# Exponential behind the transpose, adapters chosen on VectorE, softplus on ScalarE, tables loaded by hand, and a new order of the work

**Trace summary.** The page is one execution under the profiler, slowest core; times in us unless marked ns, Lnnn a source line. Parts: engine busy times, 40 slices in busy tenths (PEclk is TensorE's granted clock), DMA queues, the critical chain, the costliest instruction groups (busy, mean ns, idle before and its releaser), DMA issues.

```text
span 123.9 us, 3408 instructions; the slowest of 8 cores (123.1 to 123.9 us)
## 1 busy us (share of the span) xinstructions
PE 115.1 (93%) x1224; PEld 103.8 (84%) x1226; DVE 90.4 (73%) x325; ACT 74.8 (60%) x197; POOL 61.0 (49%) x74
## 2 busy tenths in 40 slices
PE   6999985999999999999999999999999999999930
PEld 6889974789999999999998999998787887996710
DVE  0177897988982784666579988787999978571891
ACT  4025099934634599564816596768589998816510
POOL 7025082348029008727959992974456764010150
PEclk9999999999999999999999999999999999999997
DMA  1889899987699782000000000000000000000002
GB/s 21 214 249 262 178 325 277 285 297 207 243 227 244 230 272 83 0 0 0 0 5 3 5 0 0 0 0 8 0 3 5 0 0 5 0 5 0 0 0 85
DMA packets 10160, 11.59 MB, mean 94 GB/s; under 512 B 1360, under 2 KB 6800, under 8 KB 10016
## 3 DMA queue, kind: packets, MB, share of 16 engines
q1 hardware_dynamic: 10000, 11.34, 31.5%
q10 hardware_dynamic: 144, 0.03, 0.1%
HBM read 11.11 MB, written 0.26 MB: 92 GB/s over the span
## 4 chain that ended last, share of the span: by engine, by line
PE 75%; DMA 8%; DVE 7%; SPq 3%; POOL 3%; issue 2%; DVEq 0%; POOLq 0%
PE bank L1107 22%; DMA x<-in_x 8%; PE bank L1207 6%; PE bank L1093 5%; PE bank L1094 5%; PE bank L1095 5%; PE bank L1221 4%; PE bank L1197 3%; PE bank L1276 3%; PE bank L1287 2%; PE bank L1155 2%; PE bank L1176 2%; PE bank L1228 1%; PE bank L1177 1%; PE bank L958 1%
## 5 line engine op out<-in xcount | busy, mean ns | idle before, releaser
L877 ACT ACTIVATE hid<-bank,cols 128x128 f32<-128x128 f32 (+1 forms) x96 | 30.1, 412 | 18.5 <-PE bank L1095 10.1
L1107 PE MATMUL bank<-w_in,hid 128*128 128x128 f32 x256 | 31.5, 276 | 0.0
L1107 PEld LDWEIGHTS bank<-w_in,hid 128*128 128x128 f32 x256 | 29.9, 192 | 0.7 <-issue 0.5
L387 POOL TENSOR_TENSOR rstd<-var_eps,minus_half 128x1 f32<-128x1 f32 (+1 forms) x17 | 13.0, 764 | 32.8 <-DVE var_eps L532 26.4
L405 POOL TENSOR_TENSOR bias<-bias,mask_f 128x512 f32<-128x512 f32 x16 | 20.3, 1294 | 5.5 <-DVE mask_f L675 5.5
L431 POOL TENSOR_TENSOR w_in<-w_in,mx 128x512 f32<-128x512 f32 x16 | 16.5, 1043 | 6.4 <-DVE mx L751 6.4
L1093 PE MATMUL bank<-hs_hi,w_parts 128*128 128x128 bf16 (+1 forms) x86 | 18.0, 238 | 0.4 <-DVE w_parts L646 0.4
L1095 PE MATMUL bank<-hs_lo,w_parts 128*128 128x128 bf16 (+1 forms) x86 | 18.0, 238 | 0.0
L1094 PE MATMUL bank<-hs_hi,w_parts 128*128 128x128 bf16 (+1 forms) x86 | 18.0, 238 | 0.0
L659 DVE SCALAR_TENSOR_TENSOR x<-bank,gate,x 128x128 f32<-128x128 f32 x32 | 10.4, 347 | 6.6 <-PE bank L1107 5.9
L896 ACT ACTIVATE w_in<-w_in 128x512 f32<-128x512 f32 x16 | 9.6, 628 | 2.4 <-POOL w_in L431 2.4
(11 more groups left out here) (223 smaller groups left out, 221.5 us busy)
## 6 DMA issues: line engine op xcount, KB each, us to landing
w_in<-in_w SPq DMA_DIRECT2D x7, 512.0 KB, 9.9
mats<-in_later_mats SPq DMA_DIRECT2D x1, 1552.0 KB, 13.3
w_in<-in_w SPq DMA_DIRECT2D x2, 256.0 KB, 4.5
x<-in_x SPq DMA_DIRECT2D x2, 128.0 KB, 7.0
rows<-in_rows SPq DMA_DIRECT2D x1, 256.0 KB, 9.8
out<-w_parts SPq DMA_DIRECT2D x4, 64.0 KB, 1.6
mats<-in_style_mats SPq DMA_DIRECT2D x1, 224.0 KB, 3.9
mats<-in_first_mats SPq DMA_DIRECT2D x1, 164.0 KB, 3.6
```

The source lines that it names most:

```text
L387: pool.tensor_tensor(rstd[k][:, at], var_eps[k][:, at], minus_half[:, at], ALU.pow).then_inc(s[f"rstd{k}"], 1)
L877: last = act.activation(hid[:, m % HID_RING, at], banks[HIDDEN[m % 2]][:, at], ACT.Relu, bias=col("exp_b1", e * FC + PER_BANK[t] * p + c))
L1107: last = pe.matmul(tiles_of(Y, t, e % TOGETHER[t] * N[t])[:, b, :], hid[:, m % HID_RING, c0:c0 + S], w_in[:, 1, e, c * D:(c + 1) * D], sta ...
```

**Old kernel.**

| | us |
|---|---|
| before, median of three runs | 132.5 |
| before, lowest and highest of them | 125.65, 132.58 |
| profiled execution, its own time | 125.7 |
| its span on the slowest core | 123.9 |
| spans of the eight cores | 123.1 to 123.9 |

**Computes.**

```python
# layer 0: style from a subject id, 8 experts (128 -> 512 -> 128), best 2 per token
gamma = softplus(gamma) + 1e-8
h = h_norm * gamma[:, None, :] + beta[:, None, :]
gates, idx = top_k(softmax(h_flat @ router_w), 2);  gates = gates / gates.sum(-1)
y = einsum('ned,ne->nd', relu(h @ exp_w1 + exp_b1) @ exp_w2 + exp_b2, combine);  x = x + y
# layer 1: a finite-difference step on the 128 x 128 grid, then max(., 0)
# layer 2: attention, 16 heads of 8, then an MLP (128 -> 512 -> 128)
scores = q k^T / sqrt(8) + attention_bias;  scores = where(src_mask, -inf, scores)
ctx = softmax(scores) @ v;  x = x + (ctx @ Wo + bo);  x = x + gelu2(ln(x) @ W1 + b1) @ W2 + b2
# layer 3: adapter of width 32, its matrix chosen by domain id (16 of them)
hidden = gelu(x @ down_W.T + down_b);  Wsel, bsel = expert_W[idx], expert_b[idx]
out = where(valid, hidden @ Wsel.T + bsel, hidden) + domain_emb[idx]
x = layernorm(out @ up_W.T + up_b + x)
```

**Patch.**

- The exponential is no longer a pass of ScalarE over the scores in SBUF. The shifted scores are transposed, and ScalarE applies the exponential as it copies them out of PSUM.
- The adapter matrix of each batch is chosen on VectorE, by a product with a one-hot row and a sum over the 16 adapters, and no longer by matrix products with one-hot columns. Its weights are loaded behind the expert weights, with another layout.
- Softplus takes exp(-|x|) on ScalarE, in one piece for all groups, where GpSimd took it as a power in two pieces.
- The ScalarE function tables are loaded by hand, one at the start and three later; the activations whose only use was to bring a table in are gone.
- All four lists of steps are new. Of each, the part around the first gates is shown.

```diff
-                by_dve = u in PT_DVE
-                pe.wait_ge(s["pT_dve" if by_dve else "pT_act"], sum((v in PT_DVE) == by_dve for v in range(u + 1)))
+                pe.wait_ge(s["exp"], u + 1)
...
             def probsT(u):
-                pe.wait_ge(s["exp"], u + 1)
+                pe.wait_ge(s["sub"], u + 1)
...
-            def soft(u):
-                act.wait_ge(s["sub"], u + 1)
-                act.activation(sc[:, u % SC_RING, :], sc[:, u % SC_RING, :], ACT.Exp).then_inc(s["exp"], 1)
-
             def probsT(u):
 
                 act.wait_ge(s["pT_mm"], u + 1)
                 if u >= PT_RING:
                     act.wait_ge(s["ctx_mm"], u - PT_RING + 1)
-                act.activation(pT[:, u % PT_RING, :], banks[probs_bank(u)][:, :], ACT.Copy).then_inc(s["pT_act"], 1)
+                act.activation(pT[:, u % PT_RING, :], banks[probs_bank(u)][:, :], ACT.Exp).then_inc(s["exp"], 1)
...
-            def adapter():
-
-                dve.wait_ge(s["wsel_mm"], 1)
-                dve.tensor_copy(esel[:, :], banks[ADAPT][0:A, 8 * B:9 * B]).then_inc(s["esel"], 1)
+            def adapter(b):
+
+                dve.wait_ge(s["picks"], 1)
+                dve.wait_ge(s["in_expert"], 16)
+                dve.wait_ge(s["tail_pad"], 1)
+                if b > 1:
+                    dve.wait_ge(s["chosen_w"], b - 1)
+                chain(dve.tensor_tensor(chosen_w[:, b % 2, :, :], expert_w[:, :, :], picks[:, 0, b, :].unsqueeze(2).to_broadcast([A, ED, A]), ALU.mult))
+                dve.tensor_reduce(wsel[0:A, b, :], chosen_w[:, b % 2, :, :].rearrange("a e o -> a o e"), AX_X, ALU.add).then_inc(s["chosen_w"], 1)
+
+            def adapter_bias():
+
+                dve.wait_ge(s["picks"], 1)
+                dve.wait_ge(s["in_mats"], 16)
+                for k, name in enumerate(("expert_b", "domain_emb")):
+                    last = dve.tensor_tensor(picked[:, k, :, :], picks[:, k, :, :], mat(name, p=A).unsqueeze(1).to_broadcast([A, B, ED]), ALU.mult)
+                chain(last)
+                chain(dve.tensor_tensor(picked[:, 0, :, :], picked[:, 0, :, :], picked[:, 1, :, :], ALU.add))
+                dve.tensor_reduce(esel[:, :], picked[:, 0, :, :], AX_X, ALU.add).then_inc(s["esel"], 1)
                 dve.wait_ge(s["wtmp"], 1)
-                dve.wait_ge(s["tail_pad"], 1)
-                for r in range(4):
-                    part = banks[ADAPT][A * r:A * (r + 1), 128:128 + A].rearrange("p (i b) -> p b i", b=B)
-                    last = dve.tensor_tensor(wsel[0:A, :, r:A:4], part, wtmp[:, :, r:A:4], ALU.add)
-                last.then_inc(s["wsel"], 1)
+                dve.wait_ge(s["chosen_w"], B)
+                dve.tensor_tensor(wsel[0:A, :, :], wsel[0:A, :, :], wtmp[:, :, :], ALU.add).then_inc(s["wsel"], 1)
...
-            def adapter(i):
-
-                pe.wait_ge(s["ids2"], 1)
-                pe.wait_ge(s["in_expert"], 16)
-                pe.wait_ge(s["in_mats"], 16)
-                if i == 0:
-                    pe.matmul(banks[ADAPT][0:A, 8 * B:9 * B], mat("expert_b", p=ED), onehot_v[:, :], start=True, stop=False)
-                    pe.matmul(banks[ADAPT][0:A, 8 * B:9 * B], mat("domain_emb", p=ED), onehot[0:ED, 1, :], start=False, stop=True)
-                for o in range(A // ADAPT_PARTS * i, A // ADAPT_PARTS * (i + 1), 4):
-                    last = pe.matmul(banks[ADAPT][:, 128 + o:128 + o + B], expert_w[:, o:o + 4, :].rearrange("e o a -> e (o a)"), onehot_v[:, :], start=True, stop=True)
...
-                pool.tensor_tensor(sp[:, 2, at], one_e[:, at], sp[:, 1, at], ALU.pow).then_inc(s["gam_exp"], 1)
...
-            def preload(k, function):
-
-                act.wait_ge(s["spare"], 1)
-                act.activation(spare[:, k:k + 1], spare[:, 0:1], function, bias=1.0)
+            def tables(k):
+
+                act.preload_act_table_set(("silu_and_others", "natural_log_exp_and_others", "gelu_and_others")[k])
 
             def softplus():
                 act.wait_ge(s["sty2"], 1)
                 act.activation(sp[:, 1, :], banks[HYPER][:, 4 * B:5 * B], ACT.Abs, bias=col("gamma_b")).then_inc(s["gam_abs"], 1)
                 act.activation(sp[:, 0, :], banks[HYPER][:, 4 * B:5 * B], ACT.Relu, bias=col("gamma_b"))
+                act.wait_ge(s["gam_abs"], 1)
+                act.activation(sp[:, 2, :], sp[:, 1, :], ACT.Exp, scale=-1.0).then_inc(s["gam_exp"], 1)
                 act.activation(betT[:, :], banks[HYPER][:, 5 * B:6 * B], ACT.Identity, bias=col("beta_b")).then_inc(s["bet"], 1)
-
-            def logarithm(k):
-                at = (group(0), slice(SIZES[0], B))[k]
-                act.wait_ge(s["gam_exp"], k + 1)
-                act.activation(sp[:, 3, at], sp[:, 2, at], ACT.Ln, bias=1.0).then_inc(s["gam_ln"], 1)
+                act.wait_ge(s["gam_exp"], 1)
+                act.activation(sp[:, 3, :], sp[:, 2, :], ACT.Ln, bias=1.0).then_inc(s["gam_ln"], 1)
...
 pe
-        adapter.3 first.0.0.0 first.0.0.1 logits.0 first.0.1.0 first.0.1.1 second.0.0 gateT.0 norm0.1 first.0.2.0 first.0.2.1 second.0.1 bias2.0
+        first.0.0.1 logits.0 first.0.1.0 first.0.1.1 second.0.0 first.0.2.0 first.0.2.1 norm0.1 gateT.0 second.0.1 first.0.3.0 first.0.3.1 bias2.0
...
-        expert.1 x2T.3 down.2 up.0 ffn2.3 up.1 expert.2 down.3 x4.3 up.2 expert.3 up.3""",
+        norm3.2 cxT.3 ffn1.1 ffn1.2 x2.3 ffn2.0 ffn2.1 ffn2.2 x3T.0 x3T.1 ffb.3 norm3.3 down.0 down.1 ffn1.3 x3T.2 expert.0 expert.1 x2T.3 up.0 up.1
+        ffn2.3 down.2 down.3 expert.2 expert.3 up.2 x4.3 up.3""",
...
 act
-        embed joined softplus split.0 split.1 ln.0 first.0.0.0 first.0.0.1 split.2 split.3 ln.1 preload_exp.0 gates.0 first.0.1.0 first.0.1.1 split.4
+        embed joined split.0 split.1 softplus first.0.0.0 first.0.0.1 split.2 split.3 first.0.1.0 gates.0 first.0.1.1 first.0.2.0 split.4 split.5
...
 dve
-        ids stats0.0 squares hyper1 norm0.0 style1 angles.0 ids2.0 ids2.1 stats1.0 split.0 softplus.0 slope.0 style.0 low.0 stats0.1 stats0.2 split.1
-        gates1.0 adapter split.2 split.3 gates2.0 softplus.1 norm0.1 weigh.0.0 stats1.1 gateT.0 norm0.2 split.4 split.5 split.6 slope.1 weigh.0.1
+        ids angles.0 ids2.0 stats0.0 ids2.1 squares norm0.0 hyper1 style1 stats1.0 split.0 softplus slope.0 style.0 low.0 split.1 stats0.1 stats0.2
+        gates1.0 split.2 split.3 gates2.0 norm0.1 norm0.2 weigh.0.0 angles.1 split.4 split.5 gateT.0 stats1.1 weigh.0.1 angles.2 slope.1 angles.3
+        style.1 bias2.0 weigh.0.2 stats1.2 split.6 adapter.0 weigh.0.3 split.7 gates1.1 gates2.1 weigh.0.4 slope.2 style.2 low.1 weigh.0.5 adapter.1
+        adapter.2 gateT.1 low.2 mask weigh.0.6 gates1.2 gates2.2 weigh.0.7 gateT.2 adapter.3 products.0 ff_split.0 mix.0 bias2.1 weigh.1.0 weigh.1.1
...
-        norm3.2 gelu.0 gelu.1 stats3.3 gelu.2 norm3.3 ffn2.0 ffn2.1 ffn2.2 gelu.3 stats4.0 stats4.1 stats4.2 stats4.3 norm4.0 norm4.1 norm4.2 norm4.3""",
+        stats3.2 ctx.3 norm3.2 gelu.0 gelu.1 gelu.2 stats3.3 ffn2.0 ffn2.1 norm3.3 ffn2.2 double gelu.3 stats4.0 stats4.1 norm4.0 norm4.1 stats4.2
+        stats4.3 norm4.2 norm4.3""",
...
 pool
-        constants.0 root0.0 softplus.0 root1.0 root0.1 root0.2 softplus.1 pads.1 adapter pads.0 root1.1 root1.2 constants.1 constants.2 mask.0 mask.1
+        root0.0 pads.1 pads.0 root1.0 root0.1 root0.2 constants.0 root1.1 root1.2 constants.1 mask.0 products.0 constants.2 mask.1 mask.2 mask.3
...
-                    sync.dma_start(expert_w[:, :, :], x_in["expert_w"]).then_inc(s["in_expert"], 16)
...
+            sync.dma_start(expert_w[:, :, :], x_in["expert_w"]).then_inc(s["in_expert"], 16)
             sync.dma_start(mats[:, NFIRST:NMAT], x_in["later_mats"]).then_inc(s["in_later"], 16)
```

More of the change, by code:

```diff
@@ L59 @@
                       ("beta2", 1), ("down_b", 1), ("exp_b1", E * FC), ("freq", 1),
-                      ("turn", 1), ("row", 1), ("count", E)):
+                      ("turn", 1), ("row", 1), ("count", 16)):
     COLS[_name] = (sum(w for _, w in COLS.values()), _width)
@@ L89 @@
[L89 to L96, removed]
@@ L101 @@
-    "act": """
-        embed joined softplus split.0 split.1 ln.0 first.0.0.0 first.0.0.1 split.2 split.3 ln.1 preload_exp.0 gates.0 first.0.1.0 first.0.1.1 split.4
[L103 to L110, removed]
@@ new lines @@
+        warm.5 warm.60 warm.89 warm.84 warm.93 warm.63 warm.18 warm.62 warm.95 warm.92 warm.11 warm.57 warm.58 warm.110 warm.13 warm.50 warm.15
+        warm.27 warm.2 warm.112 warm.0 warm.16 warm.106 warm.4 warm.46 warm.37 warm.47 warm.67 warm.40 warm.96 warm.107 warm.90 warm.105 warm.44
+        warm.36 warm.52 warm.8 warm.76 warm.61 warm.55 warm.75 warm.30 warm.73 warm.6 warm.23 warm.12 warm.22 warm.3 warm.10 warm.29 warm.68 warm.54
+        warm.28 joined embed warm.85 warm.74 warm.49 warm.59 warm.9 warm.65 warm.35 warm.82 warm.14 warm.66 hyper1 warm.86 warm.51 warm.64 norm0.0
@@ new lines @@
```

(95 more changed lines are left out.)

50 lines of the change are left out of this document (11 added, 39 removed).

**Outcome.** Change in run time: +3.8%.

| | us |
|---|---|
| after, median of ten runs | 130.5 (129.96 to 130.75) |
| before, the undisturbed ones of ten runs | 125.49 to 125.65 |
| ratio after / before | 1.038, 95% interval 1.036 to 1.041 |
| profiled execution: its own time, span of its slowest core | 130.95, 128.9 |
| spans of its eight cores | 126.0 to 128.9 |

In half of the executions of the kernel before, some cores ran at a lower clock and the time was about 7 us longer; those are left out of every ratio, so the kernel before counts as 125.6 us, and 130.5 us is 4.9 us slower.

A forecast was written before the change was run, and what follows sets the result against it. The prediction took TensorE to bound the kernel: 125.7 - 0.5 (start) - 1.5 (gate stall) - 1.2 (attention) + 0.7 (adapter choice) = 123.2, and with 0.4 from the tail 122.8 us, range 119.8 to 126.2.

The forecast's parts named there:

- the choice of the adapters: On VectorE, mostly from 23 us on: four choices estimated at 5.4 us of work, charged 0.7 us for late weighted sums.
- The way to the slower side: VectorE bounds from 23 to 48 us, first group's weighted sums late, TensorE waits about 5 us: 128.5 us; slower by over 2%: 0.12.
- The stall before the gate transposes: TensorE's 1.57 us wait there: table load and adapter copies go, transposes come one expert later; 1.5 us gained.
- The earlier start: Ahead of the first expert: first token statistics no longer begin behind the small operations on ids; about 0.5 us gained.
- Attention: ScalarE's pass over the scores and its hand-over to TensorE go, 9.6 us removed; only 1 to 1.5 us counted as gain.
- The tail: At the kernel's end: earlier up-projections may give 0.4 us more.
- The prediction's four gains: Earlier start 0.5 us, stall before the gate transposes 1.5, attention 1.2 in the sum, tail 0.4.

**Why the prediction was wrong.**

The main cause: the new order put a small, unhurried VectorE step, the bf16 split of the MLP bias (five operations), right ahead of the sum in the grid layer that TensorE waits for (called mix), at a time when GpSimd is busy without a pause, with a memset and then with mask additions. Each of the five operations ended only behind one of GpSimd's, 6.1 us in place of 1.3. TensorE stood for 3.5 us, and its clock fell to 1.2 GHz during that wait or within 1.6 us behind it. The changed kernel took 130.5 us. With that step alone moved elsewhere it took 125.0 us, and with only four of GpSimd's mask additions moved 125.8. The kernel before, with only that step in the bad place, went from 125.6 to 128.9 us in the lowest of four runs, and its cores waited 1.9 us for the same sum.

- **What was forecast.** 122.8 us, in a range of 119.8 to 126.2, with 0.12 for slower. The measured 130.5 us lie outside and on the slower side.
- **The step that failed.** The prediction counted the work on VectorE as a sum of durations taken from rows of the kernel before, and charged 0.7 us in all for sums that the choice of the adapters might delay. It had no term for steps that the new order only moved: the bias split was not mentioned, and no duration was taken to depend on what GpSimd does beside it. That missing term measures 5.5 us (130.5 against 125.0 with the split moved). The way to the slower side that it named, VectorE full from 23 to 48 us and 128.5 us at the end, had the engine right and the mechanism wrong: with the adapter choice left out and the split in its bad place, TensorE still waited 3.2 us for mix.
- **Why 5.5 us from a wait of 3.5.** On core 0, changed kernel against the one with the split moved, the product that waits for mix starts 3.2 us later (54.5 against 51.3 us), and the rest of the kernel takes 3.3 us longer, since behind the wait the granted clock is 0.5 for 6.8 us. Together 6.5 us, the difference of its spans (128.4 and 121.9). On core 1 the stretch at the lower clock is 3.4 us long and costs 1.8. The time is that of the slowest core, so the longest such stretch counts. In the profiled execution of the changed kernel the slowest was another, core 2 (128.9 us): its stretch behind the wait was 3.4 us long, but it had also run at 1.2 GHz from 10 to 17 us.
- **A rule that says it.** The Trainium skill, page "SBUF — State Buffer", section "SBUF: two separate sides", describes one pair of SBUF ports that VectorE and GpSimd share as an exclusive lock, wanted by a VectorE operation in a two-port mode or, against a GpSimd instruction that reads SBUF, with two SBUF inputs; whichever starts first has it for the whole instruction, and the other engine blocks. The traces agree: beside GpSimd casts and copies within SBUF went from 0.2 to between 1.1 and 1.2 us and operations with two SBUF inputs from 0.3 to 1.3, while operations with one input in PSUM stayed at 0.4 us. They agree the other way round too: a GpSimd addition that began 0.02 us behind a VectorE product of two SBUF inputs took 1.25 us in place of 0.73.
- **The choice of the adapters was under-priced.** The product with a one-hot row and the sum over 16 adapters were charged 0.7 us with the waits they cause. With the split moved, leaving the choice out took the kernel from 125.0 to 122.2 us: 2.8 us. Its work was estimated at 5.4 us and is 6.8: the product takes 0.67 us as estimated, but the sum takes 1.03 us and not 0.68. It reads its 512 elements 32 words apart, where the row it was priced from reads them in a row; that this is the reason was not tried. From 23 to 45 us VectorE then has 19.9 of 22 us to do, and TensorE waits 1.1 us for a gate copy behind two choices and 0.7 us for a weighted sum. With the split in its bad place, leaving the choice out gave only 1.7 us.
- **The stall before the gate transposes** was to give 1.5 us. It did: the wait of 1.57 us is gone, on core 1 the gates are ready at 19.97 and not at 21.45 us, and with the split moved and the choice left out layer 0 is 1.8 us shorter (66.2 to 64.4). How much of this is the table load, the copies or the later place was not separated.
- **The earlier start** was to give 0.5 us, by first statistics that do not stand behind the small operations on ids. The gain came, but not from there, so the hit was luck. On core 1 the first statistics begin at 9.9 us in both kernels: the two normalizations ahead of them now take 1.19 us beside GpSimd's memsets, and took 0.60. What moved is the first expert product, from 14.86 to 13.84 us, since eight adapter products no longer stand ahead of it on TensorE; the first second product begins 0.5 us earlier (18.0 to 17.6). In the changed kernel seven of eight cores start the experts at 13.2 to 14.9 us, and one, which ran at the lower clock from 10 to 17 us, only at 16.6.
- **Attention was to give 1 to 1.5 us** for the dropped pass of ScalarE, 9.6 us of its work. It gave nothing that shows: from the last expert product to attention's last output projection it is 26.7 us before and 26.7 us with the split moved and the choice left out. ScalarE went from 74.8 to 65.6 us of work and was not what that stretch waited for: in the kernel before, the only waits of TensorE on core 1 are 1.2 us at the start, the 1.5 us for the gates, and 0.4 us in the tail. No run put the pass back alone.
- **The tail was to give 0.4 us.** Behind attention's last output projection 0.7 us are won (15.5 to 14.8).

The ledger: 125.6, less 3.4 for what the change does well, plus 2.8 for the choice, plus 5.5 for the misplaced split, is 130.5 us. The three terms are differences between runs, so the sum closes by itself. The prediction's four gains came to 3.6; that this is near 3.4 is partly luck, with attention too high and the start and the tail too low.

**What to carry to other kernels.**

When an order of steps changes, list the steps that only moved and ask of each what the neighbouring engine does at that time. A VectorE operation inside SBUF can last as long as the GpSimd instruction beside it (here 1.15 to 1.30 us for 0.2 to 0.3), so it belongs where GpSimd is idle or where nobody waits for what comes behind it. Price an engine by what it has to do in the stretch, not by the gaps between its rows: here 17 us of work in 22 left TensorE full, and 20 us, with two long steps ahead of a gate copy, did not.

**What the runs showed of the hardware.**

- GpSimd and VectorE alternated one for one: four mask additions in 4.98 us held four VectorE operations of 0.2 to 0.3 us to 1.27, 1.18, 1.15 and 1.30 us. GpSimd's took 1.24 us each, no more than the mean of all sixteen (1.27 us). A memset on GpSimd does it too: a cast went from 0.20 to 1.08 us beside it, and in the head two normalizations from 0.60 to 1.19 us beside three memsets. Where a VectorE product of two SBUF inputs began first, it was GpSimd's addition that was held, to 1.25 us in place of 0.73.
- With a wait of TensorE of 3.5 us came a stretch at 1.2 GHz on all eight cores. On two of them (cores 0 and 7) it began 0.3 and 1.6 us before the wait ended and was 6.8 us long; on six it began 0.4 to 1.6 us behind the wait and was 3.4 us long. In the kernel before with the split in the bad place, a wait of 1.9 us was followed by such a stretch on four cores and not on the other four.
- Two of the eight cores also ran at 1.2 GHz in the head, for 6.8 us (from 10 us on) and for 3.4 us, where TensorE repeats its product of ones between small products; with the bias split moved, none did in the profiled execution. Why these two and not the others was not tried.
